# The row-sum product moved next to the products with Wv, and the running sum of probabilities moved a slot later

### What does this kernel compute?

```python
q = (x @ Wq).reshape(B, L, H, DH).transpose(0, 2, 1, 3)
k = (context @ Wk).reshape(B, R, H, DH).transpose(0, 2, 1, 3)
v = (context @ Wv).reshape(B, R, H, DH).transpose(0, 2, 1, 3)
scores = jnp.einsum('bhld,bhrd->bhlr', q, k) * SCALE
attn = jax.nn.softmax(scores, axis=-1)
out = jnp.einsum('bhlr,bhrd->bhld', attn, v)
out = out.transpose(0, 2, 1, 3).reshape(B, L, INNER)
return out @ Wo
```

### Which lines change?

The product for the row sums goes from slot 1 to slot 3, and the products with Wv from slot 5 to slot 3, right behind it; both stand ahead of the slot's weighted context. VectorE adds the exponentials two slots behind instead of one, so the last two additions of a unit fall into slots 0 and 1 of the next step. The reciprocal moves from slot 3 to 4, the multiplication by it from slot 6 to 5, and a statistic of the last step from slot 0 to 1.

```diff
# VectorE
-                if c == 0 and finished(u0):
-                    accumulate(u0 - 2, NC - 1)
+                if c < 2 and finished(u0):
+                    accumulate(u0 - 2, NC - 2 + c)
...
-                        dve.wait_ge(acc_done, i * 48 + (12 * (u0 - 1)))
+                        dve.wait_ge(acc_done, i * 48 + (12 * (u0 - 2) + (NC - NP_ + c)))
...
-                if weighed(u0) and c >= 2:
-                    accumulate(u0 - 1, c - 1)
-                if finished(u0) and c == LAG:
+                if weighed(u0) and c >= 3:
+                    accumulate(u0 - 1, c - 2)
+                if finished(u0) and c == 4:
                     dve.wait_ge(sum_ps, i * 4 + (u0 - 1))
...
-                if finished(u0) and c == 6:
+                if finished(u0) and c == 5:
                     dve.wait_ge(att_ps, i * 4 + (u0 - 1))
# TensorE
-                if finished(u0) and c == 1:
-                    pe.wait_ge(acc_done, i * 48 + (12 * (u0 - 2) + 12))
-                    for o, cols in enumerate(even_odd(acc)):
-                        last = pe.matmul(ps_x[T * o:T * o + T, 0:4 * T], ones[:], cols, start=True, stop=True)
-                    last.then_inc(sum_ps, 1)
                 if finished(u0) and c < LAG - 1:
                     weigh(u0 - 2, NC - LAG + c)
...
-                if weighed(u0) and c >= LAG:
-                    weigh(u0 - 1, c - LAG)
-                if finished(u0) and c == 5:
+                if finished(u0) and c == 3:
+                    pe.wait_ge(acc_done, i * 48 + (12 * (u0 - 2) + 12))
+                    for o, cols in enumerate(even_odd(acc)):
+                        last = pe.matmul(ps_x[T * o:T * o + T, 0:4 * T], ones[:], cols, start=True, stop=True)
+                    last.then_inc(sum_ps, 1)
+                if finished(u0) and c == 3:
                     if u0 == 2:
                         pe.wait_ge(wvo_in, 32)
                     pe.wait_ge(pc0_ready, i * 4 + (u0 - 1))
                     pe.wait_ge(pc1_ready, i * 4 + (u0 - 1))
...
                     last.then_inc(att_ps, 1)
+                if weighed(u0) and c >= LAG:
+                    weigh(u0 - 1, c - LAG)
```

More of the change, by code:

```diff
@@ L370, in slot @@
                     roots(1, slice(1, NT))
-                if u0 == NU + 1 and c == 0:
+                if u0 == NU + 1 and c == 1:
                     roots(2, slice(0, NT - 1))
```

### What does the profiler show before the change?

One profiled execution on the slowest core, in us unless ns is written; L12 is line 12 of the kernel. 1 busy time (PEld: TensorE's weight loads), 2 busy tenths in 40 slices (PEclk: granted clock), 3 DMA queues, 4 the chain that ended last, 5 costly groups with the idle time before them and its releaser, 6 DMA issues. The chain is left out here.

```text
span 1642.7 us, 27388 instructions
## 1 busy us (share of the span) xinstructions
PE 1601.4 (97%) x8976; PEld 1266.1 (77%) x8976; DVE 1191.7 (73%) x1734; ACT 990.7 (60%) x1675; POOL 946.7 (58%) x606
## 2 busy tenths in 40 slices
PE   7999999999999999999999999999999998879999
PEld 6787778777777787777877787778777775568888
DVE  4877777777677767777777777777787886675555
ACT  4666665666566666665667566656666663553332
POOL 3666575756575667575656666665666655451120
PEclk9999999999999999999999999999999998899999
DMA  6111110101020201011111111111111002001110
GB/s 225 47 40 42 40 43 22 60 21 61 12 71 11 70 12 41 31 49 35 49 33 41 42 39 43 39 43 39 43 40 42 20 1 74 29 1 58 39 38 26
DMA packets 59609, 70.13 MB, mean 43 GB/s; under 512 B 3776, under 2 KB 58320, under 8 KB 59472
## 3 DMA queue, kind: packets, MB, share of 16 engines
q1 hardware_dynamic: 59472, 68.42, 13.4%
HBM read 67.36 MB, written 1.05 MB: 42 GB/s over the span
## 5 line engine op out<-in xcount | busy, mean ns | idle before, releaser
L281 POOL TENSOR_TENSOR pT_lo<-pex,pT_hi 128x512 fp32r<-128x512 f32 (+1 forms) x416 | 598.2, 1449 | 247.8 <-ACT pT_hi L350 245.3
L344 ACT ACTIVATE sT<-ps_s 128x512 f32<-128x512 f32 (+1 forms) x416 | 247.5, 595 | 454.1 <-DVE smax L485 350.7
L448 DVE TENSOR_TENSOR acc<-acc,pex 128x512 f32<-128x512 f32 (+1 forms) x352 | 363.4, 1032 | 0.1
L568 PE MATMUL ps_s<-qk_hi,ctxT_hi 128*128 128x512 f32 (+1 forms) x832 | 339.3, 408 | 4.2 <-issue 3.0
L582 PE MATMUL ps_o<-pT_hi,ctx_hi 128*128 128x512 f32 (+1 forms) x832 | 333.4, 401 | 4.5 <-POOL pT_lo L281 3.3
L485 DVE TENSOR_TENSOR smax<-ps_s,smax 128x512 f32<-128x512 f32 (+1 forms) x352 | 241.0, 685 | 125.6 <-PE ps_s L568 122.8
L582 PE MATMUL ps_o<-pT_lo,ctx_hi 128*128 128x512 f32 (+1 forms) x832 | 329.6, 396 | 0.0
L568 PE MATMUL ps_s<-qk_lo,ctxT_hi 128*128 128x512 f32 (+1 forms) x832 | 329.1, 396 | 0.0
L568 PE MATMUL ps_s<-qk_hi,ctxT_lo 128*128 128x512 f32 (+1 forms) x832 | 328.1, 394 | 0.0
L582 PE MATMUL ps_o<-pT_hi,ctx_lo 128*128 128x512 f32 (+1 forms) x832 | 327.2, 393 | 0.0
L474 DVE TENSOR_TENSOR pex<-sT,ps_m 128x512 f32<-128x512 f32 (+1 forms) x416 | 277.2, 673 | 8.1 <-PE ps_m L607 6.6
(11 more groups left out here) (168 smaller groups left out, 1790.3 us busy)
## 6 DMA issues: line engine op xcount, KB each, us to landing
ctx_raw<-in_ctx_dram SPq DMA_DIRECT2D x64, 384.0 KB, 3.8
ctxT_raw<-in_ctxT_dram SPq DMA_DIRECT2D x48, 384.0 KB, 4.2
w_raw<-in_experts_dram SPq DMA_DIRECT2D x10, 768.0 KB, 4.7
ctxT_raw<-in_ctxT_dram SPq DMA_DIRECT2D x16, 449.0 KB, 3.7
ctx_raw<-in_ctx_dram SPq DMA_DIRECT2D x16, 65.0 KB
wq<-in_Wq_dram SPq DMA_DIRECT2D x2, 512.0 KB, 5.7
wkT<-in_WkT_dram SPq DMA_DIRECT2D x2, 512.0 KB, 6.6
wv<-in_Wv_dram SPq DMA_DIRECT2D x1, 1024.0 KB, 7.6
```

The costliest lines, as they stand in the source:

```text
L281: pool.tensor_tensor(pT_lo[0:w, m0 % NH_, :], pex[0:w, m0 % NP_, :], pT_hi[0:w, m0 % NH_, :].bitcast(F32), ALU.subtract).then_inc(lo_done, 1)
L344: act.activation(sT[0:w, c, :], ps_s[0:w, BANK[c], :], ACT.Copy).then_inc(s_ready, 1)
L448: dve.tensor_tensor(acc[0:wk, :], q, p, ALU.add).then_inc(acc_done, 1)
L568: last = pe.matmul(ps_s[0:w, BANK[c], :], a[:, t, keys(c)], b[:, u0 % 2, t, u0 // 2 % 2, :], start=t == 0 and k == 0, stop=t == KT - 1 and ...
```

### How fast was the old version?

| what | value |
|---|---|
| time, median of 3 | 1642.75 us (1641.76 to 1647.71) |
| the profiled execution: its own time / span of its profile | 1644.49 us / 1642.7 us |
| TensorE (PE) matmul busy | 1601.4 us (97%) |
| VectorE (DVE) busy | 1191.7 us (73%) |
| ScalarE (ACT) busy | 990.7 us (60%) |
| GpSimd (POOL) busy | 946.7 us (58%) |
| mean granted TensorE clock | 0.993 of full speed |
| products with Wv, L620, in 50 to 1270 us | 33.6 us busy, 896 records, no idle time before them |
| row sums, L598, whole span | 128 records, median 404 ns; idle before them (weight loads counted too) that ended with the adding on VectorE: 1.6 us in all |

### Faster or slower?

The kernel now needs 0.59% less time.

The kernel after takes 1634.01 us (median of 6 runs, 1633.02 to 1636.66); the kernel before, measured again beside it, 1645.15 us (1641.76 to 1647.71). The ratio is 0.9941 with a 95% interval of 0.993 to 0.9952: faster by 0.59%, or 9.7 us, with 7.9 to 11.5 us of 1645.15 inside the interval; the two medians differ by 11.1 us. The forecast was 1633 us, counted from the 1642.75 us that the kernel before had then shown, which is also 0.59% less. The span of the profiled execution fell by 11.1 us, from 1642.7 to 1631.6 us, at a granted clock of 0.994 (0.993 before).

A forecast was written before the change was run, and what follows sets the result against it. TensorE was taken to bound the cross attention. From 1642.75 us, 10.6 us saved by the shared block and a 1.6 us wait gone, less about 2 us, gave 1633 us, range 1626 to 1641.

The forecast's parts named there:

- TensorE bounds, and only its list counts: In the cross attention TensorE is almost always busy; other engines matter only where TensorE waits, savings only where its list shortens.
- The size, 0.33 us a unit and 10.6 us in all: Row sums next to the Wv products: one entry and exit of plain fp32 saved, 0.33 us, in thirty-two units 10.6 us.
- The name of the cost: Of the 0.78 us the row sums cost on TensorE, the remaining 0.33 us was called entering and leaving plain fp32.
- About 2 us taken off: In seven units the Wv products leave other fp32 work in slot 5, so about 2 us less gain.
- A wait of 1.6 us at the sums: TensorE's row sums waited for VectorE, 1.6 us in all; this wait should go too.
- VectorE's later additions stay off the path: VectorE idles 2.08 us just before copying `pcT`, so its later additions should not reach TensorE.
- The slower outcome: An addition slowed to 1.95 us delays `pcT` and probabilities; TensorE waits 1 us a unit, about 1664 us; slower 0.07.

### Why was the prediction right?

The main cause: standing side by side, row sums and Wv products interrupt TensorE's stream of fp32r products once a unit instead of twice, and an interruption by these products, which use half of the array each, costs 0.35 us beyond the work. With six score products put back between the two blocks and all else as in the changed kernel, the time was 1645.63 us instead of 1634.01.

- **TensorE bounds, and only its list counts.** Right. It is 97% busy before and after; its busy time fell by 11.0 us and the span by 11.1. (The group of products that the prediction calls the costliest, the first ones of the weighted context with 333.4 us busy and 4.5 us idle before them, is the second: the first ones of the scores have 339.3 us and 4.2. The step does not change by it.)
- **The size, 0.33 us a unit and 10.6 us in all.** Right within the reading: 0.78 us (sums alone) plus 1.33 us (Wv alone) became 1.76 us together, so 0.35 us, in 31 units 10.9 us; the last unit has the blocks apart. The prediction's 0.45 us for the sums' own work was an estimate that its rows do not yield, but it fits: beside the products with Wv the sums add 0.43 us. The measured gain is 9.7 us by the ratio, 7.9 to 11.5 by its interval, and 11.1 by the medians.
- **The name of the cost was wrong.** The prediction called it entering and leaving plain fp32. What the runs show is a price of plain fp32 products that use half of the array. Sums made in plain fp32 by two products that fill the array started 0.23 us behind an fp32r product, as any other, while those on half the array start 0.32 us behind. And a block of two such full products costs 0.87 us over ordinary steps, one of eight of the same shape (with Wo) 3.46, four times as much, so the full form pays nothing measurable for its entry and exit. The late second product behind a block is no mark of plain fp32 either: with the later additions alone, an fp32r product that had merely waited for GpSimd was also followed by the next only 0.33 us later, not 0.23. Whether half-array products of fp32r would pay the price too, no run shows. The sum did not suffer from the wrong name, and that is luck: both blocks here use half of the array, so either name gives one price less per unit.
- **About 2 us taken off for seven units in which Wv had stood beside other fp32 work.** Too much. That work is two transposes of 128 columns, and left alone they cost 0.23 us (601.54 to 602.23 in the trace of after, less two steps) where beside Wv they had cost 0.17 (603.57 to 605.53 before, less two steps and 1.33). Seven times 0.06 us is 0.4 us.
- **A wait of 1.6 us at the sums that should go.** It was mostly one of the weight loads. The wait of the matmuls was 0.6 us, in the last unit; in its place the products with Wv wait 1.6 us in all for `pcT`, 0.9 before. The two wrong terms, 2 us taken off the gain and 1.6 us added to it, nearly cancelled, which is luck.
- **VectorE's later additions stay off the path.** Right. Its idle time before the copies of `pcT` fell from 66.9 to 29.9 us between 50 and 1270 us, and the copy in the unit shown still ended 2.5 us before it was needed. The slower outcome, a wait of 1 us a unit, did not come in this order of work. It came when the later additions were made alone with the sums left in slot 1: 1670.13 us, with 20.7 us of TensorE waiting for the additions and in every second unit a late weighted context.
- **What the later addition is for.** With the blocks side by side and the additions at their old place the kernel took 1636.88 us, ratio to before 0.9948 (0.9931 to 0.9965), against 0.9941 (0.993 to 0.9952) with them later. VectorE then waits 19.6 us for the sums, and in seven units its reciprocal, which stands behind that wait in its list, ends only 0.13 to 0.22 us before TensorE's transposes for the next queries (0.91 us or more with the additions later); these and the products with Wq then cost 3.6 us more in all. That the wait for the sums is what makes the reciprocal late is argued from the order of the list. So most of the gain does not need the later addition (6.9 of the 10.8 us between the third unit and the last score product), and the profiled executions put some 3.6 us on it; the medians, 1636.88 and 1634.01 us, agree, but the intervals overlap.

### What carries over to other kernels?

When TensorE is the bound and a stream of products is broken by small blocks of another form, price each break by the distance between starts from the last product ahead to the second product behind, less the ordinary steps, and put two small blocks next to each other where their inputs allow it. See first which form is dear: here blocks on half of the array paid 0.35 us a break, and plain fp32 blocks on the whole array paid none that could be measured. A block that moves later gives the engine that feeds it more time; the feeder can move later too, but not by itself; and where the feeder is made to wait instead, look for a rare unit in which something else hangs on it. Before counting a wait as TensorE's, see whether its row is one of matmuls or of weight loads.

### What did the runs show of the hardware?

- Half-array products (128x64 weights of the sums and of Wv, 64x128 of Wk) start 0.32 to 0.33 us behind an fp32r product, where ordinary ones start 0.23 us behind. Full-array fp32 products with Wo and Wq and the transposes start 0.23 to 0.24 us behind. What in the engine makes this difference was not tried.
- Two full-array products for the sums cost 0.87 us over ordinary steps, two half-array ones side by side 0.78. Eight full-array products with Wo, of the same shape as the full sums, cost 3.46 us, from these rows of the timeline of after (564.83 to 568.75, less two steps):

```profile
564.83 0.40 PE L582 MATMUL ps_o<-pT_lo,ctx_hi 128*128 128x512 f32 x1
565.07 3.61 PE L631 MATMUL ps_y<-wo,attT 128*128 128x256 f32 x16
568.33 0.58 PE L568 MATMUL ps_s<-qk_hi,ctxT_hi 128*128 128x512 f32 x1
568.75 0.39 PE L568 MATMUL ps_s<-qk_hi,ctxT_lo 128*128 128x512 f32 x1
```

That is 0.43 us a product for the two and for the eight, so the full form is all work. If the two halves run side by side in the time of one full product, 0.43 us, which is an estimate, 0.35 us of their 0.78 is overhead, the 0.35 that a shared block saves.
- A second product comes 0.31 to 0.34 us behind the first, instead of 0.23, also where the stream of fp32r products was broken by a wait alone: in the trace with the later additions alone, all 18 such breaks of 0.4 to 0.6 us show it.
- An addition on VectorE (two SBUF inputs) that starts while a subtraction of GpSimd runs ends later, in the two rows shown about 0.55 us behind GpSimd's end; one that starts first takes its 0.68 us.
